# Places of the sixth batch on VectorE, last row numbers in a gap, dispatches of a transformer block with routed experts regrouped

## What was changed

VectorE works out the places of the sixth batch (index `NB - 3`) too, straight from the ranks in PSUM, in the slots behind them. GpSimd's two operations on the row numbers `dest` leave `gates` for `rows_to`; those of the last batch are done right behind the gates of the seventh. The seventh batch's logits go from slot 2 to slot 4 of their group, behind the transposes of the last sums of values, and its routing follows from slot 5. All eight dispatches of the sixth batch are put ahead of the last batch's normalisation (six before), all eight of the seventh ahead of the last gates (seven before, and one behind them), and the load of the second expert waits accordingly.

```diff
--- before.py
+++ after.py
@@ -59,14 +59,16 @@
     (3, 6, "logT", "act", -1, 0),
 ]
 
+
 SMALL_APART = [
+    (0, 4, "logit", "dve", -2, 0),
     (1, 6, "rank", "dve", -2, 0), (3, 4, "rank", "dve", -2, 0), (3, 4, "zT", "act", 2, 0), (3, 6, "qv", "act", 2, 0),
 ]
 
 ROUTE = {(0, 3): (2, 3), (0, 5): (4, 5), (0, 6): (6,), (0, 7): (7,),
          (2, 0): (8,), (2, 1): (9,), (2, 2): (10,), (2, 3): (11,), (2, 5): (12,), (2, 6): (13,),
          (3, 0): (14,), (3, 1): (15,), (3, 2): (16,), (3, 5): (17, 18), (3, 6): (19, 20), (3, 7): (21,)}
-ROUTE_APART = {(0, 3): (2, 3), (0, 5): (4, 5, 6, 7), (0, 6): (8, 9, 10), (0, 7): (11, 12, 13),
+ROUTE_APART = {(0, 5): (2, 3, 4, 5, 6, 7), (0, 6): (8, 9, 10), (0, 7): (11, 12, 13),
                (1, 5): (14, 15), (1, 7): (17, 18, 19, 20, 21)}
 E_GAP, E_GAP_APART = (2, 4), (1, 1)
 
@@ -84,15 +86,17 @@
 
 def apart(name, i, part):
 
-    return name == "rank" and i in (NB - 2, NB - 1) or name in ("zT", "qv") and part == 0 and i in (0, 1)
+    if name == "logit":
+        return i == NB - 2
+    return name == "rank" and i >= NB - 3 or name in ("zT", "qv") and part == 0 and i in (0, 1)
 
 
 def pieces(b, g):
 
     if b == NB:
-        table = {0: [(3, range(0, 6))], 1: [(3, range(6, 8))]}
+        table = {0: [(3, range(0, 8))]}
     elif b == NB + 1:
-        table = {0: [(3, (0, 2, 4, 6, 1, 3, 5))]}
+        table = {0: [(3, (0, 2, 4, 6, 1, 3, 5, 7))]}
     else:
         table = {1: [(3, range(0, 2))], 2: [(3, range(2, 5))], 3: [(3, range(5, 8))]}
     return [(behind, rows) for behind, rows in table.get(g, []) if b - behind >= 0]
@@ -419,16 +423,11 @@
                 need(sp, y_bias, 2 * (e - 1))
                 weights_2(e, r)
 
-            def rows_in(i):
-
-                batches = len(range(i, NB - 1, RECS))
-                return 16 * (2 * TT * batches - (1 if (NB - 2) % RECS == i else 0))
-
             for i in range(RECS):
-                sp.wait_ge(rec_out[i], rows_in(i))
+                sp.wait_ge(rec_out[i], 16 * 2 * TT * len(range(i, NB - 1, RECS)))
             sp.wait_ge(lower_out, 16 * TT)
             rows(0, 0)
-            sp.wait_ge(higher_out, 16 * (TT + 1))
+            sp.wait_ge(higher_out, 16 * TT)
             rows(1, 1)
             for e in range(2, NE):
                 expert(e, e % 2)
@@ -835,7 +834,7 @@
 
 
                 by_pool = i < NB - 2
-                n = 13 * i + (18 - 13) * (i == NB - 1)
+                n = 13 * i + (18 - 13) * max(0, i - (NB - 3))
                 n += (0, 0, 0, 1, 2, 3, 4, 5, 6, 7, 8, 9, 10, 12, 12, 13, 13, 14, 15, 16, 17, 18)[h]
 
                 def step(ins):
@@ -996,7 +995,7 @@
                             normalise_last(k)
                 if live(i, NB):
                     for h in (ROUTE_APART if i == NB - 2 else ROUTE).get((g, j), ()):
-                        if h < 16 or h > 16 and i == NB - 1 or i == NB - 2:
+                        if h < 16 or h > 16 and i >= NB - 3 or i == NB - 2:
                             route(i, h)
 
             for G in range(FIRST, LAST):
@@ -1207,6 +1206,14 @@
                     pool.tensor_scalar(r[:, tt, :, 0:C], x2_all[:, k, tt:tt + 1, :].broadcast_to([P, 2, C]),
                                        ln_b[:, 2, tt:tt + 1], ln_b[:, 1, tt:tt + 1], ALU.add, ALU.mult)                        .then_inc(y_norm, 1)
 
+            def rows_to(k):
+
+                need(pool, dest_q, 2 * k)
+                pool.tensor_scalar(rec[k % RECS][:, :, :, C + 1].bitcast(I32), dest[:, :, :], 1.0, 0.0,
+                                   ALU.mult, ALU.add).then_inc(dest_q, 1)
+                pool.wait_ge(dest_q, 2 * k + 1)
+                pool.tensor_scalar(dest[:, :, :], dest[:, :, :], 1.0, float(T), ALU.mult, ALU.add).then_inc(dest_q, 1)
+
             def gates(k):
 
                 pool.wait_ge(mask_done, k + 1)
@@ -1228,10 +1235,6 @@
                 pool.tensor_tensor(rec[k % RECS][:, :, :, C].rearrange("p t c -> p c t"), share[:, :, :],
                                    den[:, :].rearrange("p (a t) -> p a t", a=1).broadcast_to([P, 2, TT]), ALU.mult)\
                     .then_inc(gates_done, 1)
-                pool.tensor_scalar(rec[k % RECS][:, :, :, C + 1].bitcast(I32), dest[:, :, :], 1.0, 0.0,
-                                   ALU.mult, ALU.add).then_inc(dest_q, 1)
-                pool.wait_ge(dest_q, 2 * k + 1)
-                pool.tensor_scalar(dest[:, :, :], dest[:, :, :], 1.0, float(T), ALU.mult, ALU.add).then_inc(dest_q, 1)
                 pool.wait_ge(dest_q, 2 * k + 2)
                 pool.wait_ge(gates_done, k + 1)
 
@@ -1318,14 +1321,17 @@
                     if b == 0:
                         pool.wait_ge(dve_c, 3)
                     add_bias(b)
-                if live(b - 3, NB - 2) and g == 0:
+                if live(b - 3, NB - 3) and g == 0:
                     work_out_places(b - 3)
                 for behind, rows in pieces(b, g):
                     dispatch(b - behind, rows)
                 if live(b - 2, NB) and g == 3:
+                    if b - 2 < NB - 1:
+                        rows_to(b - 2)
                     gates(b - 2)
+                    if b - 2 == NB - 2:
+                        rows_to(NB - 1)
             dispatch_last(NB - 1, 0, range(TT), lower_out)
-            dispatch_last(NB - 2, 1, range(TT - 1, TT), higher_out)
             dispatch_last(NB - 1, 1, range(TT), higher_out)
 
             def scatter(e, r):
```

## The program it belongs to

```python
x = x + attention(layernorm(x))        # x (8, 512, 128), 16 heads of 8
y = layernorm(x).reshape(4096, 128)
logits = relu(y @ rw1 + rb1) @ rw2 + rb2             # 8 experts
vals, ids = top_k(logits, 2); probs = softmax(vals)
pos = cumsum(one_hot(ids), axis=0) - 1               # place in the expert's queue
keep = pos < 512                                     # capacity of an expert
disp[ids, pos] += y * keep                           # (8 experts, 512, 128)
eo = relu(disp @ ew1 + eb1) @ ew2 + eb2              # hidden 512
x = x + sum over the two choices of eo[ids, pos] * probs * keep
```

## Where the time went without the edit

| what | before |
|---|---|
| median time, us | 544.35 (544.2 to 544.65) |
| profiled execution: time, span, us | 546.02, 544.2 |
| mean granted clock of TensorE | 0.948 |
| busy: TensorE, VectorE, ScalarE, GpSimd, us | 486.5, 422.8, 341.0, 335.4 |
| indirect DMA issues of rows in the loop (L1290): count, busy us, mean ns | 55, 55.0, 1000 |
| chain that ended last: TensorE, VectorE, DMA, GpSimd | 64%, 14%, 6%, 5% |

### One profiled run, no edit

One profiled execution on the slowest core, in us unless ns is written; L12 is line 12 of the kernel. 1 busy time (PEld: TensorE's weight loads), 2 busy tenths in 40 slices (PEclk: granted clock), 3 DMA queues, 4 the chain that ended last, 5 costly groups with the idle time before them and its releaser, 6 DMA issues.

```text
span 544.2 us, 9902 instructions
## 1 busy us (share of the span) xinstructions
PE 486.5 (89%) x3083; PEld 182.6 (34%) x3083; DVE 422.8 (78%) x999; ACT 341.0 (63%) x666; POOL 335.4 (62%) x779
## 2 busy tenths in 40 slices
PE   6699999999999998999999999989999657999920
PEld 5132223223322322232233223222222445777720
DVE  6999999988998997899989989988970531245454
ACT  2038877988788786878887887868788201222100
POOL 5858345745475767777886886678176774255440
PEclk9569999999999998999999999999999969899975
DMA  7435554565455457443533334273210002244258
GB/s 210 77 72 85 99 109 110 103 139 125 98 98 111 91 100 137 110 71 59 108 65 58 68 66 79 40 101 52 48 24 4 5 5 78 76 124 138 66 189 307
DMA packets 127916, 50.40 MB, mean 93 GB/s; under 512 B 105850, under 2 KB 120012, under 8 KB 127864
## 3 DMA queue, kind: packets, MB, share of 16 engines
q1 hardware_dynamic: 123064, 44.82, 39.6%
q0 software_dynamic: 3072, 2.52, 1.8%
q10 hardware_dynamic: 1728, 2.43, 1.2%
HBM read 13.64 MB, written 14.78 MB: 52 GB/s over the span
## 4 chain that ended last, share of the span: by engine, by line
PE 64%; DVE 14%; DMA 6%; POOL 5%; issue 5%; ACT 3%; SPq 2%; POOLq 0%; ACTq 0%; DVEq 0%
PE ps L512 18%; PE ps L480 13%; DVE neg_max L965 10%; PE ps L498 8%; PE ps L626 5%; PE ps L554 5%; PE ps L612 5%; PE ps L544 3%; ACT probs L680 3%; DMA qm<-qa 2%; POOL dispatched_rows L1290 2%; PE ps L549 2%; PE ps L564 1%; DMA probs<-expert_rows 1%; DMA x_all<-in_L_attn_x_dram 1%
## 5 line engine op out<-in xcount | busy, mean ns | idle before, releaser
L965 DVE TENSOR_REDUCE neg_max<-ps 128x1 f32<-128x512 f32 x512 | 323.5, 683 | 27.1 <-PE ps L498 25.0
L680 ACT ACTIVATE probs<-ps 128x512 f32<-128x512 f32 x512 | 275.5, 604 | 58.0 <-PE ps L480 57.6
L512 PE MATMUL ps<-probs,va 128*25 128x512 f32 x1024 | 135.6, 602 | 0.4 <-ACT probs L680 0.4
L498 PE MATMUL ps<-ks,qs 64*128 64x512 bf16 x512 | 126.0, 392 | 8.6 <-DMA qs<-qa 5.0
L480 PE MATMUL ps<-qm,ks 64*128 64x512 bf16 x512 | 113.2, 388 | 6.0 <-DMA qm<-qa 3.2
L480 PEld LDWEIGHTS ps<-qm,ks 64*128 64x128 bf16 x512 | 28.8, 93 | 168.6 <-ACT probs L680 129.6
L1290 POOL DMA_INDIRECT dispatched_rows<-rec,slot x55 | 55.0, 1000 | 17.2 <-issue 15.3
L1335 POOL DMA_INDIRECT expert_rows<-q,meta x32 | 31.1, 973 | 36.1 <-DVE q L1035 30.3
L1174 POOL TENSOR_SCALAR qa<-neg_max 128x16 bf16<-128x16 f32 x32 | 8.4, 261 | 71.5 <-DVE neg_max L965 71.5
L498 PEld LDWEIGHTS ps<-ks,qs 64*128 64x128 bf16 x512 | 34.4, 96 | 36.5 <-DVE neg_max L965 25.1
L554 PE MATMUL ps<-yT,rw_s 128*128 128x512 f32 x64 | 36.1, 655 | 1.2 <-ACT yT L714 0.8
(11 more groups left out here) (160 smaller groups left out, 565.4 us busy)
## 6 DMA issues: line engine op xcount, KB each, us to landing
expert_rows<-blank SPq DMA_DIRECT2D x16, 256.0 KB, 2.9
w<-in_L_ffn_ew_dram SPq DMA_DIRECT2D x16, 256.0 KB, 3.2
probs<-expert_rows SPq DMA_DIRECT2D x16, 256.0 KB, 4.8
dispatched_rows<-blank SPq DMA_DIRECT2D x4, 520.0 KB, 3.2
rec_l<-dispatched_rows SPq DMA_DIRECT2D x8, 260.0 KB, 4.0
x_all<-in_L_attn_x_dram SPq DMA_DIRECT2D x8, 256.0 KB, 4.7
out_dram<-probs ACTq DMA_DIRECT2D x8, 256.0 KB, 5.3
dispatched_rows<-rec,slot POOLq DMA_INDIRECT x64, 2.2
```

What stands on the lines that cost most here:

```text
L498: pe.matmul(side_bank("plain", X, 2 * u + i), qs[X % 2][head, pair, tt * P:(tt + 1) * P], ks[X % 4][head, pair, :], start=True, stop=True) ...
L512: mm = pe.matmul(acc[32 * h:32 * h + VSTEP, :], va[b % 3][:, st, at:at + VSTEP], probs[:, st, h, :], start=(n == 0 and st == 0), stop=(n = ...
L680: act.activation(probs[:, st, 2 * pair + i, :], act_bank("exp", G, 2 * j + i), ACT.Exp, scale=SCALE).then_inc(act_read, 1)
L965: v.tensor_reduce(neg_max[X % 2][:, pair, tt, i, :], side_bank("plain", X, 2 * u + i), AXIS.X, ALU.max, negate=True).then_inc(dve_read, 1)
```

## Timing with the edit

Run time stayed within half a per cent, down by 0.35%.

The changed kernel takes 542.64 us (median of 13 runs, 541.0 to 543.83) against 544.43 us for the kernel before (543.12 to 547.88) in the same session; the ratio is 0.9965, 95% interval 0.9951 to 0.9979. That is 1.9 us less, with anything from 1.1 to 2.7 us inside the interval.

The account below looks back on a forecast made before the run. GpSimd's back-to-back dispatches set the pace to 456 us, then matrix products and transfers without slack; transposes 1.4 us earlier, about 0.25 us of logit delay and a third of 1.5 us for the clock gave 542.7 us, range 541.0 to 544.0.

Parts of the forecast that it names:

- one indirect dispatch fewer between the last gates and the load of the second expert's rows: GpSimd's final dispatches: one of nine removed, 1.27 us; second expert's load predicted 1.7 us earlier, near 459.5 us.
- the idle time: TensorE between the first expert's first layer and the second expert's load: 0.97 us of standing idle, predicted to go.
- the later logits: Seventh batch's logits, moved later: predicted to hold the residual sum up by about 0.25 us.
- the places on VectorE: Sixth batch: GpSimd starts it about 2.5 us earlier, paying for eight dispatches before the last normalisation instead of six.
- the first load 0.45 us earlier: First expert's load: two short operations between last gates and first dispatch removed, 0.45 us; last slots ready just in time.
- the clock: Second expert's products: granted clock falls after the idle time; without that up to 1.5 us more, a third counted.

## Afterwards

### Why the prediction was right

Times "behind the last sums" count from the end of TensorE's last sums of values (the end of attention) in the same trace; ratios are to the time of the kernel before, with their 95% intervals.

**The main cause: one indirect dispatch fewer between the last gates and the load of the second expert's rows.** In the kernel before, nine dispatches stood there, 1.27 us from one start to the next, and TensorE, done with the first expert's products, waited 0.97 us for that load. In the changed kernel eight stand there, the last one begins 35.23 us behind the last sums instead of 36.44, TensorE goes on after 0.03 us, and the transposes of the second expert begin at 40.09 instead of 41.20. With the ninth dispatch put back into the changed kernel they were at 41.16 again, and the kernel took 544.2 us, ratio 0.9985 (0.9969 to 1.0001) against 0.9965 (0.9951 to 0.9979); these intervals overlap, so here the trace says more than the times. With the ninth dispatch left out of the kernel before, and nothing else changed, the kernel took 542.76 us, ratio 0.9969 (0.9948 to 0.999). The forecast had the transposes 1.4 us earlier, 0.97 of it by the idle time and 0.45 by an earlier first load, and took off about 0.25 us for the later logits. The trace has 1.11 us: 0.94 of idle time, and 0.17 at the first load.

**What paid for it: the places on VectorE.** The forecast said that the sixth batch would start 2.5 us earlier on GpSimd and that this makes room for eight of its dispatches ahead of the last normalisation instead of six. It started 2.4 us earlier, and GpSimd then still waited 1.32 us for the statistics of the normalisation. With the places back on GpSimd the kernel took 545.3 us, ratio 1.0015 (0.9998 to 1.0032), and the transposes of the second expert were at 41.20 again; the trace shows 1.1 to 1.2 us of that loss, the rest of the 2.7 us stays open. Regrouping the dispatches of the seventh batch alone in the kernel before gave 546.09 us, ratio 1.0012 (0.9991 to 1.0033), no gain: between the seventh batch's slots and the last gates GpSimd had no idle time to put a dispatch into.

**A term that did not come: the first load 0.45 us earlier.** The forecast took 0.45 us off by moving two operations on the row numbers out from between the last gates and the final dispatches, and saw the last slots just in time for that. The first final dispatch began at 26.21 us behind the last sums instead of 26.17, and the fourth, the last one that the first load waits for, at 30.12 instead of 30.08. The mis-sized term is the delay by the later logits, forecast at 0.25 us. The routing of the seventh batch that follows from them stands in front of the last residual sum on VectorE. Before the change its mask and its slots were at

```profile
425.06 0.19 DVE L920 TENSOR_TENSOR mask<-chosen 128x32 bf16<-128x32 f32 x1
...
432.03 0.17 DVE L957 CAST slot<-slot_f 128x8 int32<-128x8 f32 x1
```

and after it the mask was at

```profile
424.12 0.19 DVE L919 TENSOR_TENSOR mask<-chosen 128x32 bf16<-128x32 f32 x1
```

The mask was done 5.22 us behind the last sums before and 5.96 us after the change, 0.74 us later, and only 0.24 us of that was covered by the wait for the output projection: the residual sum came 0.44 to 0.6 us later. That passed on. The slots of the seventh batch were ready at 12.75 us instead of 12.17, so that its dispatches began 0.89 us earlier than before (13.54 against 14.43), which does not pay for the eighth one; they ended at 23.58 instead of 23.16, the last gates at 25.38 instead of 24.95, and the 0.45 us was used up. The last slots themselves, at 25.12 instead of 24.58, would have allowed little more. With the ninth dispatch put back, one dispatch fewer stood ahead of the last gates, and the first final dispatch waited for the slots and began at 26.04:

```profile
445.70 1.05 POOL L1286 DMA_INDIRECT dispatched_rows<-rec,slot  x1 [1.17 <-DVE slot L961]
```

With the logits back in slot 2 the residual sum was at 5.47 as before, and the kernel took 542.24 us against 542.64 us (overlapping intervals). The 0.17 us at the first load came behind its last dispatch, which was no earlier, so nothing ties them to the change.

**A term whose reason fell: the clock.** The forecast counted a third of 1.5 us for the second expert's products, on the ground that the clock fell there because of the idle time. The pair of traces shows even more (8.59 us before, 6.91 after, in the second expert's products and the layer behind). But with the ninth dispatch put back there were 1.13 us of idle time at the same place and the products took 1.95 us at the full clock. In all eight traces the clock fell in the long idle stretch at about 440 us and once more in the 50 us behind attention, at one of three places: in the output projection (five of them, in one already at the transposes ahead of it), in the router's products (two), in the second expert's (one, the kernel before). Nothing that the change does was shown to choose among them, so 1.68 us of the pair of spans are not put down to it.

**The total.** 542.7 us were forecast and 542.64 measured. This closeness is partly luck: of the terms only the idle time came as forecast, the reason for the clock's 0.5 us fell, the shown part is 1.1 us, and the runs say 1.9 (1.1 to 2.7). What else there is between them, if anything, stays open. The record has one hint: TensorE's mean granted clock was 0.9513 on average over the 13 runs of the changed kernel and 0.9468 over the 54 of the kernel before in the sessions of the experiments. Among those 54, a clock higher by 0.01 went with a time shorter by 2.1 us, so 0.0045 more would, by estimate, be worth 0.95 us. Whether the change or the session brought the higher clock was not tested, and without the ninth dispatch the kernel before gained 1.7 us (0.5 to 2.8) at 0.947. One candidate is that a fall of the clock in the output projection costs less now, since VectorE's routing covers it: behind the last sums the residual sum came at 5.91 us without and 5.95 to 6.11 us with a fall there when the logits were late, and at 5.47 without and 6.39 and 6.84 us with one when they stood in slot 2. That is read from single traces and was not timed by itself.

### What to carry to other kernels

When indirect dispatches on GpSimd go out back to back, count how many stand between the last decision and the load that waits for all of them: each was 1.27 us here, and sending one earlier paid only once the queue had a gap ahead (here an idle VectorE made one). Work moved on an in-order engine to let other work pass delays whatever stands behind it; look for what it is ahead of, here the residual sum of the last batch. Compare two traces from a common event near the change, and do not book a fall of TensorE's clock as gain or loss of the change before a second trace shows it at the same place.

### What was not expected of the hardware

The granted clock of TensorE fell to 0.50, the 1.2 GHz level, in stretches that follow only short idle times: with the logits back in slot 2 at 431.6 us, inside the router's first products, behind 0.84 us of idle time (the eight instructions took 5.37 us instead of 3.67), while with the ninth dispatch put back 1.13 us of idle time in front of the second expert left it at 1.00. The Trainium skill, in "TensorE: Matmul & The Clock Gate", section "What's actually happening", says that the throttled rate is the default and that activity releases it. The traces agree for the long idle time: TensorE does nothing for 3.7 us while VectorE routes the last batch, the clock falls to 0.50 inside that stretch, at 439.4 us before the change and 439.6 us after it, and it is back at 1.00 at 449.7 and 446.4 us, during the filling products. Which of the short idle times lets it fall is not to be read from these traces, and it differed from trace to trace.
